# Second block's Q projections moved to pairs 14 to 20 of the attention stage, with steps taken in twos from pair 14

### Which function is being tuned?

```python
x = x + attn(layernorm(x))
x = x + ffn(layernorm(x))

def attn(x):                            # x: 4 x 2048 x 2048
    q, k, v = x @ Wq.T, x @ Wk.T, x @ Wv.T          # 2048, 512, 512 wide
    a_dot = softmax(qh @ kh.T / 8) @ vh              # per head, 64 wide
    sigma_q = elu(q)                                 # 4 groups of 512
    a_mem = sigma_q @ memory / (sigma_q @ memory_norm)
    w = sigmoid(memory_weight)
    return a_dot * (1 - w) + a_mem * w

def ffn(x):
    gate = silu(x @ w_gate * s_gate)                 # 2048 -> 8192
    return ((gate * (x @ w_up * s_up)) @ w_down) * s_down
```

### What does the change do?

The chunks of the second block's Q that ran in pairs 3, 5, 8 and 11 move to pairs 14 to 20, which now have two or three chunks each (16 in all, before 12). A rule is added for the place of the norm matmuls where a pair has three. From pair 14 on (before: from pair 21 on) TensorE takes two steps together: two pairs of scores, then the V products of both, then the filler of both.

```diff
-Q1_AT = {3: (0,), 5: (1,), 8: (2,), 11: (3,), 14: (4, 5), 15: (6,), 16: (7, 8), 17: (9, 10), 18: (11,), 19: (12, 13),
-         20: (14, 15)}
-
+Q1_AT = {14: (0, 1), 15: (2, 3), 16: (4, 5, 6), 17: (7, 8), 18: (9, 10, 11), 19: (12, 13), 20: (14, 15)}
+
+TWOS_FROM = 14
 
 F_FROM = 21
 N_EARLY = 4 * (32 - F_FROM)
@@ def pair_groups(P):
     js = Q1_AT.get(P, ())
-    small = [("qn", js[0], 1)] if len(js) == 2 else []
+    small = [("qn", js[0], 1)] if len(js) >= 2 else []
     big = [("q", P + 2, 0)] if P < 14 else []
...
     big += [("q", j, 1) for j in js]
     if len(big) == 1:
         return norms + md + big + mf + ls
+    if len(js) == 3:
+        return norms + big[:2] + small + big[2:] + [("qn", js[1], 1)]
     return norms + md + big[:1] + mf[0:2] + big[1:] + small + mf[2:4] + ls
@@ def run_pe(t):
             for P in range(32):
                 for k in range(16):
-                    if P < F_FROM:
+                    if P < TWOS_FROM:
                         scores(P, k)
                         for key, c in FILL[P][k]:
                             part(key, c)
```

### Where does the old version spend its time?

How to read it: one execution, slowest core, us unless ns; L and a number is a source line. 1 busy time by engine, 2 the same in 40 slices (tenths; PEclk the granted TensorE clock), 3 DMA queues, 4 the chain that set the end, 5 groups by cost and what they waited for, 6 DMA issues and landing times.

```text
span 2153.2 us, 30094 instructions; the slowest of 8 cores (2138.8 to 2153.2 us)
## 1 busy us (share of the span) xinstructions
PE 2062.7 (96%) x9688; PEld 855.9 (40%) x9688; DVE 804.8 (37%) x1338; ACT 786.4 (37%) x1276; POOL 505.9 (23%) x656
## 2 busy tenths in 40 slices
PE   3898999999999999999999999999999999999999
PEld 1443222223223333334444444444444444444444
DVE  5542456576686344353352122222222222222222
ACT  2334989999887777670100100000100100000100
POOL 0000216445422534444111111111111111111111
PEclk9999999999999999999999999999999999999999
DMA  8533211122213222223444444456444444444446
GB/s 201 155 85 95 37 33 30 30 40 70 50 30 118 69 79 79 69 79 139 146 151 152 156 147 156 150 178 208 149 157 149 154 153 151 156 149 155 151 153 195
DMA packets 73555, 258.65 MB, mean 120 GB/s; under 512 B 8512, under 2 KB 8768, under 8 KB 71360
## 3 DMA queue, kind: packets, MB, share of 16 engines
q0 software_dynamic: 61344, 222.98, 34.2%
q1 hardware_dynamic: 12064, 33.76, 4.5%
HBM read 169.29 MB, written 8.39 MB: 83 GB/s over the span
## 4 chain that ended last, share of the span: by engine, by line
PE 85%; DVE 6%; ACT 4%; issue 3%; DMA 2%; DVEq 0%; ACTq 0%; POOL 0%; SPq 0%; POOLq 0%
PE pf L339 66%; PE pav L368 9%; PE ps L357 6%; ACT et L734 3%; PE ps L284 3%; PE ps L274 2%; DMA ring<-x 1%; DMA q<-wvt 1%; DVE bst L433 1%; DVE rm L503 1%; DVE qm L499 1%; DVE q L491 0%; PE pav L262 0%; DVE et L447 0%; DVE bias_s L472 0%
## 5 line engine op out<-in xcount | busy, mean ns | idle before, releaser
L339 PE MATMUL pf<-q,ring 128*128 128x512 bf16 x4096 | 897.6, 380 | 4.3 <-DVE q L595 2.6
L734 ACT ACTIVATE et<-ps,bias_s 128x512 bf16<-128x512 f32 x1024 | 621.5, 706 | 125.4 <-PE ps L359 119.6
L339 PEld LDWEIGHTS pf<-q,ring 128*128 128x128 bf16 x4096 | 399.7, 98 | 492.1 <-issue 13.5
L702 ACT ACTIVATE th<-pf,sg_s 128x512 f32<-128x512 f32 x128 | 88.1, 688 | 1038.0 <-PE pf L339 1037.9
L770 POOL DMA_DIRECT2D ring<-wf x384 | 204.6, 533 | 1072.8 <-PE pf L339 1055.1
L339 PE MATMUL pf<-fused,ring 128*128 128x512 bf16 x2048 | 447.3, 379 | 0.3 <-DVE tm L510 0.3
L339 PEld LDWEIGHTS pf<-fused,ring 128*128 128x128 bf16 x2048 | 200.0, 98 | 242.9 <-issue 2.4
L368 PE MATMUL pav<-et,v_tm 128*128 128x512 bf16 x1024 | 285.5, 381 | 4.1 <-DVE fused L550 3.3
L525 DVE SCALAR_TENSOR_TENSOR sqb<-th,pf 128x512 bf16<-128x512 f32 x128 | 88.0, 687 | 432.8 <-ACT th L702 432.6
L357 PE MATMUL ps<-q,k_fm 64*128 64x512 bf16 x512 | 185.5, 385 | 23.9 <-ACT et L734 22.9
L532 DVE SCALAR_TENSOR_TENSOR fused<-pf,su_s,sqb 128x512 bf16<-128x512 f32 x128 | 96.1, 750 | 275.0 <-PE pf L339 274.6
(11 more groups left out here) (103 smaller groups left out, 1077.0 us busy)
## 6 DMA issues: line engine op xcount, KB each, us to landing
ring<-wf POOLq DMA_DIRECT2D x384, 512.0 KB, 3.4
ring<-wqt POOLq DMA_DIRECT2D x32, 512.0 KB, 5.2
ring<-x SPq DMA_DIRECT2D x11, 1024.0 KB, 8.9
q<-x SPq DMA_DIRECT2D x5, 1024.0 KB, 6.2
x1a<-xt SPq DMA_DIRECT2D x1, 4096.0 KB, 15.9
x1b<-xt SPq DMA_DIRECT2D x2, 2048.0 KB, 9.7
yt<-x1a SPq DMA_DIRECT2D x16, 256.0 KB, 4.1
yt<-x1b SPq DMA_DIRECT2D x16, 256.0 KB, 4.0
```

The costliest lines, as they stand in the source:

```text
L339: ins = t.matmul(bank, w, rhs, start=(c == 0), stop=(c == n - 1))
L702: a.activation(th[:], fbank[GI[key] % 2][:], AF.Tanh, scale=sg_s[:, 16 * qt + it:16 * qt + it + 1]).then_inc(S["th"], 1)
L734: a.activation(et[:, (2 * n + s) % 10, :], sbank[2 * (n % 2) + s][:], AF.Exp, bias=bias_s[:, 2 * P + s:2 * P + s + 1], scale=0.125).then_i ...
```

### How fast was the old version?

| | before |
|---|---|
| median of 3 runs | 2155.61 us (2154.59 to 2217.34) |
| profiled execution, its own time | 2154.99 us |
| span of the profiled execution, slowest core | 2153.2 us (cores 2138.8 to 2153.2) |
| PE busy | 2062.7 us (96%) |
| DVE busy | 804.8 us (37%) |
| ACT busy | 786.4 us (37%) |
| POOL busy | 505.9 us (23%) |
| chain that ended last, by engine | PE 85%, DVE 6%, ACT 4%, issue 3%, DMA 2% |

### Did it help?

Slower: a run takes 1.2% more time than it did.

The changed kernel took 2191.61 us as the median of 4 runs (2188.92, 2194.30, 2173.60 and 2441.87), beside 2155.10 us for the kernel before in the same rounds. In the runs of 2194.30 and 2441.87 us the cores of one die had a lower granted clock than the others, so the ratio leaves such runs out on both sides: 1.0119, 95% interval 1.0078 to 1.0159, slower by about 1.2%.

The account below looks back on a forecast made before the run. Pairs 0 to 20 were taken to run between nearly equal ScalarE and TensorE bounds, the rest unchanged. Early pairs gain 5 us, late pairs lose 4: net minus 1 us, 2154.5 us, between 2147 and 2162.

Parts of the forecast that it names:

- The forecast for pairs 14 to 20: Late pairs: plus 3.8 (15, 16), plus 4.2 (18), minus 5.4 (17, 19, 20), plus 1.5 stall; sum plus 4 us.
- twos give back 1.8 us per pair where TensorE is the bound: Late pairs: without fillers a pair on TensorE takes 13.6 us in singles, 11.8 us in twos.
- The price of four more chunks: Late pairs: TensorE's 0.219 us per filler; pair 15 from 21.7 to 23.6, 16 from 21.1 to 23.0, 18 from 18.8 to 23.0.
- a stall behind VectorE's reciprocals: Pair 18: second norm's reciprocals take 3.33 us in one piece, three chunks' evacuations queue with them; plus 1.5 us.
- The early gain: Pairs that lose a chunk: pair 3 falls 2.3 us to ScalarE's 18.8, pairs 5, 8, 11 perhaps 0.9 each; 5 us.
- The rival: Pairs 18 to 20: VectorE sets them, twos give nothing, extra evacuations hold back the fillers' two PSUM banks; about 2163 us.

### Why was the prediction wrong?

The prediction was 2154.5 us, no difference to speak of; the kernel became 1.2% slower, 14.8 us of it in the changed code (the span of the median core). The main cause is in pairs 14 to 20, which went from 160.3 to 188.5 us: about 19 us because four chunks of Q were added to pairs where TensorE had hardly any room left (on one core it was idle 9.0 of 159.9 us), and 8 to 9 us because steps in twos, meant to save time, added waits. Pairs 0 to 13 gave 13.1 us back. Apart, the new places alone lost 0.25% and the twos alone 0.32% (4.4 and 9.4 us on the median core).

The forecast for pairs 14 to 20 was plus 4 us, and they took 28.2 more. Of the 24 us between, 20 belong to the twos and 4 to the price of the chunks; the early pairs, which gained 8 us more than forecast, hid a third of it.

**The step that failed most: "twos give back 1.8 us per pair where TensorE is the bound".** The prediction took that from steps with ten filler matmuls in two, and subtracted it from six pairs, 10.8 us in all. Measured, twos added 9.1 us in the new places (188.5 against 179.4 with single steps there): about 20 us between forecast and measurement. With the old places they added 8.4. Twos did save TensorE work there (150.9 to 147.9 us busy on one core), but idle time went from 9.0 to 19.8 us. Pairs 17, 19 and 20, which kept two chunks each and were to gain 1.8 us, took 2.3, 4.3 and 2.0 us more. Two things took the gain:

- The order inside a pair of steps. In single steps the V products stand behind the filler; in twos they stand ahead of it. The first V products of a pair need banks that VectorE copies out only behind the norms and bias chains of the last chunks, so TensorE waited (1.74 us in pair 19) with ready filler behind it, and on most cores ran at a lower granted clock after it. With VectorE copying first, pairs 14 to 20 fell by 8.2 us (some 2 us of it came back in pair 21), with the filler issued first by 7.3 us: this is shown, and it is most of what twos cost in the new places. The cost sits where the wait is: on one core steps 4 and 5 of the seven pairs, in which the first V products stand, took 34.1 us in twos and 24.4 in single steps, all the other steps 154.5 and 155.7.
- The lockstep with ScalarE. With about four fillers in two steps TensorE's own work is near ScalarE's 2.42 us, and with score buffers for two steps only, the second scores wait for an exponential to end while ScalarE then waits for the next scores. Two steps took 2.59 to 2.69 us, single steps 2.58. With exponentials cut to 384 columns two steps in twos fell to 2.37 to 2.47 us, single steps stayed at 2.58. So the saving taken from ten fillers is there, but only where ScalarE is well out of the way.

The Trainium skill, "Perfetto Trace Analysis", section "Optimization Strategy", says that a gap which repeats through a stretch, on the engine that should be saturated, can mean too few buffers for the next tile. The trace has such a gap, 0.16 to 0.26 us on ScalarE every two steps; whether more score buffers would close it was not tried; with the shorter exponential two steps took 0.2 us less.

The stall could be seen in the trace of the kernel before. In pair 4, which begins with the norms of two chunks, TensorE on core 5 waits for such copies in single steps, and the scores behind the wait are at the lower clock (0.60 us each, 0.39 elsewhere):

```profile
273.17 0.38 PE L368 MATMUL pav<-et,v_tm 128*128 128x512 bf16 x1 [1.22 <-DVE fused L550]
...
274.23 0.60 PE L357 MATMUL ps<-q,k_fm 64*128 64x512 bf16 x1
```

**The price of four more chunks was too low by its waits.** The prediction gave a chunk TensorE's time, 3.7 us; TensorE's busy time grew by 15.5 us for four with single steps, as that price says. What it left out were waits: pairs 14 to 20 lost 19.1 us in all with the places alone. Pair 15, with two chunks and the memory term, rose by 7.0 us with the places alone and by 9.1 in the changed kernel; 1.9 was forecast. With the places alone, on one core, 4.3 us of that were TensorE's work and 2.7 idle time, of which 1.7 were the wait for VectorE's copies. Pair 18, from one chunk to three, came out near the forecast, in part by luck: a rise of 4.2 us and 1.5 for a stall behind VectorE's reciprocals was forecast, and it rose by 4.9, but from 23.4 us, not from the 18.8 that the prediction started at. The reciprocals did take 3.33 us, but that TensorE waited for them is not shown: its waits for VectorE in that pair come to 0.8 us on core 5.

**The early gain was too small.** It was put at 5 us, 2.3 in pair 3 and 0.9 each in 5, 8 and 11; it measured 13.1. Pair 3 gave 2.2 us, the other three 1.7 to 1.8 each. The rest was overlooked: the pair after each of them, which begins with the norm of the chunk, gave 2.6, 1.0, 1.1 and 1.1 us. The prediction held ScalarE's exponentials for the floor of whole pairs and took no account of waits between the engines at a pair's start. In pair 4 the wait for the copies shown above (1.4 us in all) and the low clock behind it are gone in the changed kernel; why pairs 6, 9 and 12 gained was not tested.

**The rival had the direction and half the size.** It said that VectorE, not TensorE, sets pairs 18 to 20, so that twos give nothing there and the fillers are held back, and gave 2163 us, 7.4 more than before; the median core rose by 14.8. The waits were for VectorE, in pairs 15 and 17 too, but what made most of them was the place of two copies in its order, since another order of the same work took 8.2 us off the stage. Its load is not ruled out beside that: on core 5 VectorE was busy 84% of pairs 18 to 20 in the changed kernel, and 92% and 91% of pairs 19 and 20 before, so it left little for twos to gain there. Whether it would have held them was not tested.

**The clock.** On one core the granted clock fell to the lower of its levels (1.2 instead of 2.4 GHz) in four stretches of pairs 14 to 20, before in one. Behind the 1.74 us wait of pair 19 four V products took 1.78 us instead of 1.04. The Trainium skill, "TensorE: Matmul & The Clock Gate", section "Wait — 56ns, not 53.3ns?", gives 215.7 ns at the higher and 426.7 ns at the lower clock from one 512-column matmul to the next; the trace agrees: filler matmuls start 0.215 to 0.216 us apart at the higher level and, in pair 17 behind the copies, 0.426 to 0.427 at the lower. On that core the four stretches went to none with the filler first and to one with the copies first, so most of them came with the waits and are a part of the twos' price.

### What carries over to other kernels?

A saving per step that was read from a stage where one engine is far ahead holds only there; where two engines are nearly equal, price the step by the loop between them (buffers, order of issue), not by one engine's sum. When steps are merged, look at what the merged order puts ahead of ready work: one product that waits for a copy blocked everything behind it. And work moved out of a crowded place pays in the neighbouring places too, but where it goes to engines without idle time it costs its full price and the waits that it brings (19.1 us here for 14.9 of TensorE's work).

### What did the runs show of the hardware?

A wait of TensorE could cost more than its own length. In pairs 15, 17, 19 and 20 on core 5 the waits behind VectorE's copies were followed by a stretch at the lower granted clock: in pair 19 the way from the second of two scores to the next scores took 4.75 us, and 2.16 us once the copies came first, where the waits shown were 1.74 and 0.22 us.

It did not do so each time. On core 4 the waits for the copies in pairs 19 and 20 were as long (2.0 and 1.8 us, on core 5 2.0 and 1.5), and the granted clock stayed at the higher level. Over the cores, those with four low stretches took 188.5 to 189.5 us for pairs 14 to 20, the one with three 186.7 and the two with two 185.7: about 1.4 us a stretch, an estimate from these numbers. What made the difference between the cores is not shown.
